# Score operands interleaved by fours, half the stacking transfers, and idle products on TensorE

### Which function is being tuned?

```python
q = (h @ wq.T).reshape(Bx, Tx, NH, HD).transpose(0, 2, 1, 3)      # 4 x 1024 tokens, NH = 4, HD = 16
k = (h @ wk.T).reshape(Bx, Tx, NKV, HD).transpose(0, 2, 1, 3)     # NKV = 2
v = (h @ wv.T).reshape(Bx, Tx, NKV, HD).transpose(0, 2, 1, 3)
q = q * cos + _rotate_half(q) * sin
k = k * cos + _rotate_half(k) * sin
k = jnp.repeat(k, NREP, axis=1)
v = jnp.repeat(v, NREP, axis=1)
scores = jnp.einsum('bhtd,bhsd->bhts', q, k) / jnp.sqrt(jnp.float32(HD))
scores = jnp.where(causal[None, None], scores, jnp.float32(-1e+30))
att = jax.nn.softmax(scores, axis=-1)
y = jnp.einsum('bhts,bhsd->bhtd', att, v).transpose(0, 2, 1, 3).reshape(Bx, Tx, Cx)
x = x + y @ wo.T
...
weights = jnp.sum(tp[..., None] * jax.nn.one_hot(ti, NE, dtype=flat.dtype), axis=1)    # top 2 of 8 experts
for e in range(NE):
    hh = jax.nn.silu(flat @ w1[e].T) * (flat @ w3[e].T)
    out = out + weights[:, e:e + 1] * (hh @ w2[e].T)
```

### What was edited?

Operands that stood in blocks of 16 partitions now stand on every fourth partition: kind 0 of each four holds the maxima or the ones, kinds 1 to 3 the three parts. One transfer then moves 32 partitions, those of both key heads. The query heads are reordered in the weights to allow it. Values and denominators alternate in the same way by twos. GpSimd blanks the stacks after the padding copies instead of ahead of them. TensorE gets products whose result nobody reads: 16 in the value projection and one with each slot ahead of the first probability unit.

```diff
         def stack_queries(queue, b):
             for a in range(HEADS // KV):
-                for g in range(KV):
-                    src = CHAN * (b % 2) + HD * (2 * g + a)
-                    for at, part in ((0, high), (HD, high), (3 * HD, low)):
-                        queue.dma_start(QT[CHAN * g + at:CHAN * g + at + HD, b, a, :].bitcast(F32),
-                                        part[src:src + HD, b // 2, :].bitcast(F32)).then_inc(queries_in[b], 16)
+                src = CHAN * (b % 2) + 32 * a
+                for kind, part in ((1, high), (2, high), (3, low)):
+                    queue.dma_start(QT[kind:P:4, b, a, :].bitcast(F32),
+                                    part[src:src + 32, b // 2, :].bitcast(F32)).then_inc(queries_in[b], 16)
...
             def stack_keys(b):
-                for g in range(KV):
-                    src = CHAN * (b // 2) + 32 * (b % 2) + HD * g
-                    for at, part in ((0, khigh), (HD, klow), (3 * HD, khigh)):
-                        sp.dma_start(KT[CHAN * g + at:CHAN * g + at + HD, b, :].bitcast(F32),
-                                     part[src:src + HD, :].bitcast(F32)).then_inc(keys_in[b], 16)
...
+                src = CHAN * (b // 2) + 32 * (b % 2)
+                for kind, part in ((1, khigh), (2, klow), (3, khigh)):
+                    sp.dma_start(KT[kind:P:4, b, :].bitcast(F32),
+                                 part[src:src + 32, :].bitcast(F32)).then_inc(keys_in[b], 16)
...
-                for h in range(HEADS):
-                    r = CHAN * (h // 2) + 32
-                    sp.dma_start(cut(QT[r:r + 2, b, h % 2, :], half).bitcast(F32),
-                                 placing[2 * h:2 * h + 2, k % 2, :].bitcast(F32)).then_inc(max_placed[k % 2], 16)
+                for a in range(HEADS // KV):
+                    sp.dma_start(cut(QT[0:P:32, b, a, :], half).bitcast(F32),
+                                 placing[4 * a:4 * a + 4, k % 2, :].bitcast(F32)).then_inc(max_placed[k % 2], 16)
...
-                for h in range(HEADS):
-                    sp.dma_start(cut(rden, k % 2)[32 * h:32 * h + HD],
-                                 cut(attn_o[b], half)[32 * h + HD:32 * h + 2 * HD]).then_inc(den_in[k % 2], 16)
+                sp.dma_start(cut(rden, k % 2)[0:P:2], cut(attn_o[b], half)[1:P:2]).then_inc(den_in[k % 2], 16)
...
-            pool.memset(kt_flat.bitcast(F32), 0.0).then_inc(pads_blank, 1)
-            pool.memset(qt_flat.bitcast(F32), 0.0).then_inc(pads_blank, 1)
-            pool.wait_ge(pads_blank, 5)
-            pool.memset(kt_flat[32:34].bitcast(F32), 1.0).then_inc(pads_blank, 1)
-            pool.memset(kt_flat[96:98].bitcast(F32), 1.0).then_inc(pads_blank, 1)
-            pool.wait_ge(pads_blank, 7)
...
+            pool.memset(kt_flat.bitcast(F32), 0.0).then_inc(pads_blank, 1)
+            pool.memset(qt_flat.bitcast(F32), 0.0).then_inc(pads_blank, 1)
+            pool.wait_ge(pads_blank, 5)
+            for r in range(0, P, 32):
+                pool.memset(kt_flat[r:r + 1].bitcast(F32), 1.0).then_inc(pads_blank, 1)
+            pool.wait_ge(pads_blank, 9)
...
+            def keep_clock():
+
+                pe.matmul(ps[:, 5, :], masks[0:CHAN, 0, :], masks[0:CHAN].rearrange("p m s -> p (m s)"), start=True, stop=True)
+
             def values():
...
+                pe.wait_ge(masks_in, 16)
...
+                            if j % 2 == 0:
+                                keep_clock()
...
+            FIRST_PROB = pe_work.index(("prob", 0))
             for kind, n in pe_work:
                 if kind == "slot":
                     max_slot(n)
+                    if n < FIRST_PROB:
+                        keep_clock()
```

More of the change, by code:

```diff
@@ L63, in param_columns @@
     return out, at
-HEAD_ORDER = [0, 2, 1, 3]
+HEAD_OF = [0, 2, 1, 3]
 def max_units():
@@ L77, in max_units @@
         if n < 3:
-            units += [(tb, s0, n, (0, 1)), (tb, s0, n, (2, 3))]
+            units += [(tb, s0, n, (0, 2)), (tb, s0, n, (1, 3))]
         else:
-            units += [(tb, s0, n, (h,)) for h in HEAD_ORDER]
+            units += [(tb, s0, n, (h,)) for h in range(HEADS)]
     return units
@@ L376, in stack_keys @@
             def stack_keys(b):
-                for g in range(KV):
-                    src = CHAN * (b // 2) + 32 * (b % 2) + HD * g
-                    for at, part in ((0, khigh), (HD, klow), (3 * HD, khigh)):
-                        sp.dma_start(KT[CHAN * g + at:CHAN * g + at + HD, b, :].bitcast(F32),
-                                     part[src:src + HD, :].bitcast(F32)).then_inc(keys_in[b], 16)
-            sp.wait_ge(pads_blank, 7)
+                src = CHAN * (b // 2) + 32 * (b % 2)
+                for kind, part in ((1, khigh), (2, klow), (3, khigh)):
+                    sp.dma_start(KT[kind:P:4, b, :].bitcast(F32),
+                                 part[src:src + 32, :].bitcast(F32)).then_inc(keys_in[b], 16)
+            sp.wait_ge(pads_blank, 9)
             sp.wait_ge(rot_split, 2)
@@ L479, in _ @@
                                  .broadcast_to([P, STRIDE, VARS])).then_inc(pad_ready, 1)
+            pool.memset(kt_flat.bitcast(F32), 0.0).then_inc(pads_blank, 1)
[4 more added lines that the diff above has]
+            pool.wait_ge(pads_blank, 9)
             pool.wait_ge(patches_ready, BATCH)
             flatV = V.rearrange("p b j g d -> p (b j g) d")
-            pool.memset(flatV[:, :, HD:32], 1.0).then_inc(v_blank, 1)
+            pool.memset(flatV[:, :, 1:32:2], 1.0).then_inc(v_blank, 1)
             for i in range(len(rot_items)):
@@ L516, in split_weights @@
                 pool.wait_ge(moe_w_in, 32)
-                pool.wait_ge(keys_in[BATCH - 1], 16 * 3 * KV)
+                pool.wait_ge(keys_in[BATCH - 1], 16 * 3)
                 pool.wait_ge(logits_t, max(n for n, (k, gi) in enumerate(steps) if HALVES[k][0] < 2) * 2 + 2)
@@ L672, in place_values @@
                 p = b // 2
-                act.activation(V[:, b, :, :, 0:HD].rearrange("p j g d -> p (j g) d"),
+                act.activation(V[:, b, :, :, 0:32:2].rearrange("p j g d -> p (j g) d"),
                                ps[:, 3 + b % 2, 2 * P * p:2 * P * (p + 1)].rearrange("p (n d) -> p n d", d=HD),
@@ L688, in denominators_log @@
             def denominators_log(k):
-                act.wait_ge(den_in[k % 2], 16 * HEADS * (k // 2 + 1))
+                act.wait_ge(den_in[k % 2], 16 * (k // 2 + 1))
                 act.activation(cut(rden, k % 2), cut(rden, k % 2), ACT.Ln).then_inc(den_log, 1)
@@ L733, in place_max @@
                 if k >= 2:
-                    act.wait_ge(max_placed[k % 2], 16 * HEADS * (k // 2))
+                    act.wait_ge(max_placed[k % 2], 16 * HEADS // KV * (k // 2))
                 act.activation(placing[:, k % 2, :], ps[0:2 * HEADS, slot_bank("turn", k, 0), :], ACT.Copy).then_inc(max_staged, 1)
@@ L756, in _ @@
                 act.wait_ge(logits_t, n + 1)
-                act.activation(PT[:, G % 4, a::2, 0:w], ps[:, bank:bank + 2, 0:w], ACT.Exp,
+                act.activation(PT[:, G % 4, 2 * a:2 * a + 2, 0:w], ps[:, bank:bank + 2, 0:w], ACT.Exp,
                                scale=float(HD) ** -0.5).then_inc(probs_ready, 1)
@@ L966, in find_max @@
                 src = ps[:, at % 3, 0:nh * ns * P].rearrange("p (h s) -> p h s", h=nh)
-                dst = maxima[:, tb // 4, h:h + nh, tb % 4] if s0 == 0 else maxima_far[:, h:h + nh, tb - 4]
+                to = maxima[:, tb // 4, :, tb % 4] if s0 == 0 else maxima_far[:, :, tb - 4]
+                dst = to[:, h::2] if nh > 1 else to[:, h:h + 1]
                 dve.tensor_reduce(dst, src, AX.X, ALU.max).then_inc(maxed, 1)
@@ L1272, in max_slot @@
                 if unit_order.index((b, i)) in first_unit:
-                    pe.wait_ge(keys_in[b], 16 * 3 * KV)
-                    pe.wait_ge(queries_in[b], 16 * 3 * HEADS)
+                    pe.wait_ge(keys_in[b], 16 * 3)
+                    pe.wait_ge(queries_in[b], 16 * 3 * HEADS // KV)
                 tb, s0, ns, heads = units[i]
                 nh = len(heads)
-                rows = rows_of(heads[0] // 2)
+                rows = rows_of(heads[0] % 2)
                 diag = s0 + ns == tb + 1
@@ L1286, in max_slot @@
                     at = n * ns * P
-                    mm = pe.matmul(ps[:, bank, at:at + ns * P], QT[rows, b, h % 2, P * tb:P * (tb + 1)],
+                    mm = pe.matmul(ps[:, bank, at:at + ns * P], QT[rows, b, h // 2, P * tb:P * (tb + 1)],
                                    KT[rows, b, P * s0:P * (s0 + ns)], start=not diag, stop=True, skip_group_check=diag)
@@ L1301, in prob_unit @@
                 if a == 0 and j == 0:
-                    pe.wait_ge(max_placed[k % 2], 16 * HEADS * (k // 2 + 1))
+                    pe.wait_ge(max_placed[k % 2], 16 * HEADS // KV * (k // 2 + 1))
                 if n >= 2:
@@ L1321, in pv_group @@
                 for h in range(HEADS):
```

(7 more changed lines are left out.)

### What does the profiler show before the change?

One profiled execution on the slowest core, in us unless ns is written; L12 is line 12 of the kernel. 1 busy time (PEld: TensorE's weight loads), 2 busy tenths in 40 slices (PEclk: granted clock), 3 DMA queues, 4 the chain that ended last, 5 costly groups with the idle time before them and its releaser, 6 DMA issues.

```text
span 532.8 us, 7185 instructions
## 1 busy us (share of the span) xinstructions
PE 423.2 (79%) x2702; PEld 214.2 (40%) x2702; DVE 272.0 (51%) x458; ACT 216.7 (41%) x335; POOL 117.2 (22%) x103
## 2 busy tenths in 40 slices
PE   3999675567964099998999896279598999999995
PEld 3655221132752044543454442044343544444442
DVE  0014736628554059676876580026549555555552
ACT  0026416076100043486575866162543334433431
POOL 9400000003300011020412073102323212222222
PEclk9999959679755569599989987679989999999998
DMA  8840002000656600000000000459170342400000
GB/s 300 337 160 1 0 0 80 1 1 3 104 94 104 151 2 10 2 11 11 2 12 2 11 4 16 95 138 234 27 159 10 81 95 69 110 0 11 12 0 21
DMA packets 13934, 33.06 MB, mean 62 GB/s; under 512 B 7548, under 2 KB 7804, under 8 KB 13388
## 3 DMA queue, kind: packets, MB, share of 16 engines
q1 hardware_dynamic: 9532, 30.63, 23.2%
q10 hardware_dynamic: 4368, 1.97, 1.3%
HBM read 21.32 MB, written 1.18 MB: 42 GB/s over the span
## 4 chain that ended last, share of the span: by engine, by line
PE 56%; DVE 13%; SPq 11%; ACT 10%; DMA 5%; issue 4%; POOLq 0%; POOL 0%; DVEq 0%; ACTq 0%
PE ps L1380 12%; PE ps L1410 10%; PE ps L1124 7%; PE ps L1322 6%; SPq L350 6%; PE ps L1118 5%; PE ps L1287 4%; PE ps L1306 4%; DVE work L1087 4%; SPq L380 3%; DMA QT<-placing 2%; ACT early L757 2%; PE ps L1422 2%; SPq L406 2%; PE ps L1264 2%
## 5 line engine op out<-in xcount | busy, mean ns | idle before, releaser
L968 DVE TENSOR_REDUCE small<-ps 128x1 f32<-128x512 f32 (+3 forms) x160 | 92.7, 632 | 66.3 <-PE ps L1287 65.0
L1087 DVE TENSOR_TENSOR work<-early,ps 128x512 f32<-128x512 f32 x96 | 65.7, 686 | 73.8 <-ACT early L791 44.0
L1380 PE MATMUL ps<-QT,KT 64*128 64x512 f32 x384 | 82.0, 437 | 24.0 <-DMA QT<-low 10.5
L757 ACT ACTIVATE early<-ps 128x1024 f32<-128x1024 f32 (+3 forms) x96 | 73.8, 809 | 64.5 <-PE ps L1306 63.8
L791 ACT ACTIVATE early<-ps 128x512 f32<-128x512 f32 x96 | 56.5, 598 | 100.3 <-PE ps L1380 95.0
L1306 PE MATMUL ps<-QT,KT 64*128 64x512 f32 (+3 forms) x192 | 49.2, 461 | 27.7 <-DMA QT<-placing 23.6
L1287 PE MATMUL ps<-KT,QT 64*128 64x512 f32 (+3 forms) x192 | 67.7, 479 | 3.6 <-DVE small L968 2.2
L1124 PE MATMUL ps<-work,params 128*128 128x512 f32 (+2 forms) x104 | 51.2, 696 | 18.7 <-DVE work L862 12.3
L1380 PEld LDWEIGHTS ps<-QT,KT 64*128 64x128 f32 x384 | 39.8, 190 | 63.8 <-issue 29.4
L1410 PE MATMUL ps<-work,early 128*64 128x512 f32 x256 | 63.7, 619 | 0.8 <-DVE work L1087 0.8
L553 POOL TENSOR_TENSOR work<-work 128x512 f32<-128x512 f32 x24 | 30.8, 1282 | 121.9 <-DVE work L1075 121.9
(11 more groups left out here) (132 smaller groups left out, 400.0 us busy)
## 6 DMA issues: line engine op xcount, KB each, us to landing
early<-routing_weights SPq DMA_DIRECT2D x32, 256.0 KB, 6.2
early<-in_x SPq DMA_DIRECT2D x2, 2304.0 KB, 17.9
early<-in_x SPq DMA_DIRECT2D x2, 2048.0 KB, 12.7
QT<-high SPq DMA_DIRECT2D x32, 64.0 KB, 2.3
QT<-high SPq DMA_DIRECT2D x8, 256.0 KB, 4.7
QT<-low SPq DMA_DIRECT2D x8, 256.0 KB, 5.1
KT<-kparts SPq DMA_DIRECT2D x24, 64.0 KB, 2.3
work<-in_rope SPq DMA_DIRECT2D x2, 512.0 KB, 5.2
```

The source lines that it names most:

```text
L757: act.activation(PT[:, G % 4, a::2, 0:w], ps[:, bank:bank + 2, 0:w], ACT.Exp, scale=float(HD) ** -0.5).then_inc(probs_ready, 1)
L968: dve.tensor_reduce(dst, src, AX.X, ALU.max).then_inc(maxed, 1)
L1087: dve.tensor_tensor(hid[:, n % 6, :], silu1[:, n % 4, :], ps[:, 2 + n % 2, :], ALU.mult).then_inc(hid_ready, 1)
L1380: return pe.matmul(ps[:, bank, :], w[rows, q, i, :], cut(t[k // 2], k % 2)[rows], start=term == 0, stop=term == 2)
```

### How fast was the old version?

| | |
|---|---|
| time, median of 3 | 532.42 us (531.77 to 532.62) |
| the profiled execution | 534.54 us, its span 532.8 us |
| TensorE matmul busy | 423.2 us, 79% |
| VectorE, ScalarE, GpSimd busy | 272.0, 216.7, 117.2 us |
| mean granted clock of TensorE | 0.861 |
| chain of waits, by engine | PE 56%, DVE 13%, SyncE's queue 11%, ACT 10%, DMA 5% |
| expert weight loads | 2 of 384 KB, 4.9 us to landing; 1 of 512 KB, 6.4 us |

### Did it help?

Run time went down by 5.0%.

The changed kernel took 506.52 us (median of 4 runs, 500.68 to 507.80) against 532.10 us before (4 runs, 531.23 to 532.62): a ratio of 0.950, 95% interval 0.943 to 0.957, or 25.6 us less.

A forecast was written before the change was run, and what follows sets the result against it. It took SyncE's queue, not an engine, to bound the kernel where the change acts. Gains of 20 (stack), 5 (later maxima), 2 (denominators) and 2 (clock) sum to 29 us: 532.4 to 503.5 us, range 497 to 512.

The forecast's parts named there:

- the shorter stack: Stacking transfers ahead of the first probability product: 36 instead of 72, stack ends near 158 us, product 20 us earlier.
- saturated DMA engines: During stacking: 4.7 MB need 23 us at 205 GB/s or 29 us at 98 GB/s for 0.59; 26 taken.
- TensorE's work on the maxima: Ahead of the first probability product: 25 slots with idle products ready at 163 to 170 us, may take back a little.
- the placing of later maxima: After the first probability product: eight other waits cost about 8 us; two issues fewer in each give back about 5.
- the last denominators: Ahead of the token copies, around 345 us: three issues fewer in SyncE's queue give 2 us.
- a higher clock behind the first product: TensorE after the first probability product: a higher clock may give 2 us more.
- the moved blanking: GpSimd's blanking, moved to later: lies off the path, with no gain counted.
- The rival: Stacking copies at half rate, idle products delaying score units: near 536 us; slower by over 0.2% had chance 0.03.

The follow-up runs named there:

- the second profile: The changed kernel run once more, unaltered, for another profile: 506.25 us (504.51 to 506.78), ratio 0.954 to the kernel before.

### Why was the prediction right, and where a term was off?

The main cause: one queue issued 72 copies at 0.63 us each ahead of the transfer that the first probability product waits for, and every engine stood idle behind it in the end, TensorE for 20.6 us. Halving their number at equal bytes made the stretch from the first copy to that product 35.3 and 33.2 us in two profiles instead of 55.1 us. With the copies alone cut back into 72, in the same new layout, the stretch was 54.4 us and the kernel took 524.87 us against 506.25 us: 18.6 us of the gain of some 25 us.

- The prediction said that the queue's issuing bounds this stage and that the shorter stack brings the first product 20 us earlier. Right: 19.8 to 21.9 us in the stage, 18.6 us in time. Its own terms (stack done at 158 us, 5 us of weights, 2.5 us of placing) add up to a first product at 165.5 us, not at the 166.5 us that it names; it came at 163.0 and 161.9 us, since the stack began 3 to 4 us earlier in these profiles, which is spread. It allowed for saturated DMA engines; they moved 205 to 210 GB/s at a share of 0.81, just the pace of the issues.
- It allowed that TensorE's work on the maxima, lengthened by the idle products, would end as late as the transfers. That happened: the maxima were ready at 159.8 us in one profile, 5.3 us after the queue had issued the weights, and without the idle products at 155.8 us. It took back little: without them the placing transfers landed only at 161.4 us, behind the weights, and the first product moved by 1.5 us. In the second profile the maxima were ready at 157.6 us, and the placing transfers came last, by 1.42 us.
- It gave 5 us to the placing of later maxima with two transfers instead of four. This term was too large, and a misread row stands behind it: it took the waits for these maxima as eight, of 8 us in all. They are four places, each in the profile once for TensorE's weight loads (4.8 us) and once for its products (3.0 us), so that no more than 3.0 us of TensorE's time stood in them. The changed kernel has none of these waits. With four transfers put back alone, 1.4 us of waiting products returned and the kernel took 508.09 us (505.56 to 509.19), 0.954 of the kernel before; the changed kernel took 506.25 us (504.51 to 506.78), 0.954 too. A price in time isn't shown.
- It gave 2 us to the last denominators ahead of the token copies. Right: 2.47 us from output copy to token copies became 0.54 us, and TensorE's wait for the tokens 8.56 instead of 10.52 us. No run puts the four denominator transfers back alone.
- It gave 2 us to a higher clock behind the first product. That term was wrong. From 163 to 168 us the clock was 0.89 in one profile and 0.52 in the other, against 0.50 without the idle products, and from 168 to 175 us it was alike in all three (0.59, 0.61, 0.62). Without them the changed kernel took 503.0 us, not more, and the kernel before with them alone took 532.39 us, a ratio of 1.003 (0.9998 to 1.0071). The idle products also cost something: the maxima were ready 1.8 and 4.0 us later with them.
- It put the moved blanking off the path. Right: with it moved back the kernel took 504.37 us (501.18 to 506.01), no longer than the changed kernel.

The sum of 29 us against 25.6 us measured is thus too large by the clock term and by at least 2 us of the placing term. Beside the 18.6 us of the stack some 6 to 7 us are left. The stage from the first product to the token copies is 4.3 to 7.6 us shorter in the five profiles of kernels with the change that place the maxima in two transfers; the 3.0 us of waits for maxima and the 2.0 us of the wait for the tokens, both read from traces, make up about 5 us of that, and the rest stays open. The rival, copies onto every fourth partition at half the rate, did not occur: a 64 KB copy took 2.3 us to landing before, a 128 KB copy 2.6 us after.

### What carries over to other kernels?

When all engines idle behind a chain of DMAs and the DMA engines themselves are at 0.6, count the issues of that queue before the bytes: here a copy of 64 KB and one of 128 KB cost the same 0.63 us of the queue, and a layout that lets one access pattern cover two copies bought 18.6 us. Look at what stands in the same queue ahead of a short, urgent transfer, since it pays for all of it, and keep the transfers between a result and its consumer few even when they are tiny. Before pricing a row of waits on TensorE, count the places: its weight loads and its products each list the same wait. The Trainium skill, DMA: Bandwidth & Descriptors, section "Issuing engines are not separate DMA queues", says that issuing from several engines saves only the sequencer's time, "which is usually small relative to the DMA itself"; in this kernel that time was the bound (72 issues of 0.63 us at a DMA share of 0.6), and no run here issued from a second engine.

### What did the runs show of the hardware?

TensorE's clock did not follow its busy share. In the changed kernel TensorE was busy without a break from 145 to 160 us, with the idle products in it, at a granted clock of 0.50 (1.2 GHz), and rose to 0.99 only in the window from 160 us on; in the second profile of the same kernel it was back at 1.00 from 151 us on:

```profile
145.00:148.00 3.00, 3.00 (x27) 2.86 (x28) 0.85 (x2) 0.95 (x3) 0.00 (x0) 0.50 0.80 198
148.00:151.00 3.00, 3.00 (x24) 1.75 (x21) 2.66 (x5) 0.00 (x0) 0.00 (x0) 0.74 0.77 217
151.00:154.00 3.00, 2.97 (x24) 1.81 (x23) 2.97 (x6) 0.00 (x0) 0.00 (x0) 1.00 0.83 190
...
163.00:168.00 5.00, 4.32 (x18) 2.44 (x18) 3.74 (x6) 3.98 (x6) 1.90 (x3) 0.52 0.01 3
```

The Trainium skill, TensorE: Matmul & The Clock Gate, section "Part 1: The HAM clock gate", says that the default state is throttled and that activity releases the throttle; by the profile's busy share the first of the two profiles does not agree, with 3.00 of 3.00 us busy at 0.50 in five windows running, and what of these small products counts as activity no run here shows. What the idle products do to it can be seen all the same. Each of the six profiles of kernels that have them shows a stretch at 1.00 that begins between 149 and 166 us, while the changed kernel without them stays at 0.50 from 145 to 173 us. But in the changed kernel this stretch ran from 160 to 167 us in one profile and from 149 to 163 us in the other, and behind it the clock was 0.50 again. Idle products at such a place are therefore no sure means to a higher clock when it is wanted.
